# A decoder of two layers on one core: paired query and key projections, turned tangents and unrolled expert tiles

## The diff under test

In the opening, queries and keys are projected, taken from PSUM and squared for two batches at once (queries in the odd steps, keys in the even ones). GpSimd adds the two halves of the squares, so that each side needs one product against ones and not two. The second similarity product is gone: the tanh is taken from the lowered similarities (tokens by context), and TensorE turns it with three transposes just ahead of the pooling of that batch; the sigmoid reads the turned values from PSUM. In the last block, the loop is written out straight for 43 tiles, SyncE issues the loads and stores with 4, 3 and 3 buffers, the expert's number is read once per tile on TensorE ahead of its wait, and the gate product is announced before the up product is done.

```diff
+        qs = k.sb(s, "qs", [P, 2, C, 2 * T])
+        q2s = k.sb(s, "q2s", [P, 2, 2 * T])
...
+                def add_squares(p, n):
+                    src, out = ((q2, q2s), (k2, k2s))[n]
+                    pool.wait_ge(squared, p * 2 + n + 1)
+                    if p >= 2:
+                        pool.wait_ge(dist, 2 * (p - 1))
+                    nc.gpsimd.tensor_tensor(out[:, p % 2, :], src[:, p % 2, 0, :], src[:, p % 2, 1, :], ALU.add).then_inc(square_sums, 1)
...
-                def project_qk(b):
...
+                def project_pair(p, w, at, done):
...
+                            mm = nc.tensor.matmul(qk_ps[:, m * 2 * T:(m + 1) * 2 * T], w[:, c, m * P:(m + 1) * P],
+                                                  k.x_feat[:, c, p * 2 * T:(p + 1) * 2 * T], start=(c == 0), stop=(c == C - 1))
...
                 def distances(b):
...
-                    for c in range(C):
-                        nc.tensor.matmul(out, k.ones[:, 0:T], k2[:, lane, c, :], start=False, stop=False)
-                    for c in range(C):
-                        mm = nc.tensor.matmul(out, q2[:, lane, c, :], k.ones[:, 0:T], start=False, stop=(c == C - 1))
+                    pe.wait_ge(square_sums, (p + 1) * 2)
+                    nc.tensor.matmul(out, k.ones[:, 0:T], k2s[:, lane, cols], start=False, stop=False)
+                    mm = nc.tensor.matmul(out, q2s[:, lane, cols], k.ones[:, 0:T], start=False, stop=True)
...
                 def similarities(b):
...
-                    for j in range(KC):
-                        for c in range(C):
-                            mm = nc.tensor.matmul(simT_ps[0:KT, j * T:(j + 1) * T],
...
+                def turn_tanh(b):
+                    pe.wait_ge(tanhed, b + 1)
+                    if b:
+                        pe.wait_ge(sig_ready, b)
                     for j in range(KC):
+                        mm = nc.tensor.transpose(thT_ps[0:KT, j * T:(j + 1) * T], th[:, b % 4, j * KT:(j + 1) * KT], k.ident[0:T, 0:T])
...
                     if 0 <= i - 9 < NB:
+                        turn_tanh(i - 9)
                         pool_tokens(i - 9, sum(len(norms(j - 1)) for j in range(i)))
...
+                    nc.scalar.activation(th[:, b % 4, :], low[:, b % 2, :], ACT.Tanh, scale=-0.5,
+                                         bias=ab[0:T, 1, 1:2]).then_inc(tanhed, 1)
...
-TILES += TILES % 2
...
+            @block.sync
+            def _(sp):
...
+                for i in range(TILES + 7):
+                    if i < TILES:
+                        load(i)
+                    if 0 <= i - 2 < TILES:
+                        load_biases(i - 2)
+                    if 0 <= i - 7 < TILES:
+                        store(i - 7)
...
+                def project(j):
+                    e = expert[j % 4] = pe.value_load(tile_expert[0:1, j:j + 1], min_val=0, max_val=E - 1)
                     pe.wait_ge(x_kept, j + 1)
...
+                def project_out(j):
...
-                    e = pe.value_load(tile_expert[0:1, bass.ds(j, 1)], min_val=0, max_val=E - 1)
+                    e = expert[j % 4]
...
-                pipelined(pe, TILES, 4, body)
+                for i in range(1, TILES + 4):
...
```

More of the change, by code:

```diff
@@ L323, in phase_kernel_and_cluster_attention @@
         cvec = k.sb(s, "cvec", [T, D])
[L324 to L327, removed]
+        qs = k.sb(s, "qs", [P, 2, C, 2 * T])
+        ks = k.sb(s, "ks", [P, 2, C, 2 * T])
+        q2 = k.sb(s, "q2", [P, 2, C, 2 * T])
+        k2 = k.sb(s, "k2", [P, 2, C, 2 * T])
+        q2s = k.sb(s, "q2s", [P, 2, 2 * T])
+        k2s = k.sb(s, "k2s", [P, 2, 2 * T])
         vo = k.sb(s, "vo", [T, 4, D])
@@ L355, in phase_kernel_and_cluster_attention @@
         agg = spare(3036, KT, 2, KC, D)
-        th = spare(4572, KT, 4, KC, T)
-        sig = spare(5916, KT, 2, KC, T)
+        th = spare(4572, T, 4, NK)
+        sig = spare(6072, KT, 2, KC, T)
         qk_ps = k.ps(s, "qk_ps", [P, 512])
@@ L382, in phase_kernel_and_cluster_attention, with queries_at, keys_at @@
         SEL, AVG = 6, 3
+        PAIRS = NB // 2
+        def queries_at(i):
+            return [0] if i == 0 else [(i + 1) // 2] if i % 2 and i < NB - 1 else []
+        def keys_at(i):
+            return [i // 2] if i % 2 == 0 and i < NB else []
         def norms(i):
@@ L431, in _ @@
                                allow_small_or_imprecise_dtypes=True).then_inc(rank_made, 1)
+                def add_squares(p, n):
[4 more added lines that the diff above has]
+                    nc.gpsimd.tensor_tensor(out[:, p % 2, :], src[:, p % 2, 0, :], src[:, p % 2, 1, :], ALU.add).then_inc(square_sums, 1)
+                for p in range(PAIRS):
+                    add_squares(p, 0)
+                    add_squares(p, 1)
             @block.tensor
@@ L447, in make_weights @@
                     nc.tensor.matmul(sim_ps[:, 0:2], k.ones[0:1, :], ab_row[:, :], start=True, stop=True).then_inc(ab_spread, 1)
-                def project_qk(b):
+                def project_pair(p, w, at, done):
                     pe.wait_ge(w_loaded, 16 * 3)
[L451 to L455, removed]
-                            for c in range(C):
-                                mm = nc.tensor.matmul(qk_ps[:, (g + m) * T:(g + m + 1) * T], w[:, c, m * P:(m + 1) * P],
-                                                      k.x_feat[:, c, b * T:(b + 1) * T], start=(c == 0), stop=(c == C - 1))
-                    mm.then_inc(proj, 1)
+                    pe.wait_ge(feat_in[2 * p // GB], 16)
+                    if at:
+                        pe.wait_ge(qk_ready, at)
+                    for m in range(C):
+                        for c in range(C):
+                            mm = nc.tensor.matmul(qk_ps[:, m * 2 * T:(m + 1) * 2 * T], w[:, c, m * P:(m + 1) * P],
+                                                  k.x_feat[:, c, p * 2 * T:(p + 1) * 2 * T], start=(c == 0), stop=(c == C - 1))
+                    mm.then_inc(done, 1)
                 def project_v(b):
@@ L469, in project_v @@
                                               start=(c == 0), stop=(c == C - 1))
-                    mm.then_inc(proj, 1)
+                    mm.then_inc(v_proj, 1)
                 def distances(b):
-                    lane = b % 2
-                    pe.wait_ge(qk_ready, (b + 1) * 4)
+                    p, half = divmod(b, 2)
+                    lane, cols = p % 2, slice(half * T, half * T + T)
+                    pe.wait_ge(qk_ready, (p + 1) * 4)
                     if b:
@@ L530, in similarities @@
                                               start=(c == 0), stop=(c == C - 1))
+                    mm.then_inc(sims, 1)
+                def turn_tanh(b):
+                    pe.wait_ge(tanhed, b + 1)
                     if b:
-                        pe.wait_ge(tanhed, b)
+                        pe.wait_ge(sig_ready, b)
                     for j in range(KC):
-                        for c in range(C):
-                            mm = nc.tensor.matmul(simT_ps[0:KT, j * T:(j + 1) * T],
-                                                  ctx_feat[:, lane, c, j * KT:(j + 1) * KT], k.x_feat[:, c, b * T:(b + 1) * T],
-                                                  start=(c == 0), stop=(c == C - 1))
-                    mm.then_inc(sims, 1)
+                        mm = nc.tensor.transpose(thT_ps[0:KT, j * T:(j + 1) * T], th[:, b % 4, j * KT:(j + 1) * KT], k.ident[0:T, 0:T])
+                    mm.then_inc(th_turned, 1)
                 def pool_tokens(b, turned_before):
@@ L562, in _ @@
                     if 0 <= i - 9 < NB:
+                        turn_tanh(i - 9)
                         pool_tokens(i - 9, sum(len(norms(j - 1)) for j in range(i)))
-                    if i < NB:
-                        project_qk(i)
+                    for p in queries_at(i):
+                        project_pair(p, wq, 4 * p, q_proj)
+                    for p in keys_at(i):
+                        project_pair(p, wk, 4 * p + 2, k_proj)
                     if i == 0:
@@ L584, in _, with squares @@
             def _(act):
[L585 to L590, removed]
+                def squares(p, n):
+                    src, out, scale = ((qs, q2, 0.5), (ks, k2, 1.0))[n]
+                    act.wait_ge(qk_ready, p * 4 + n * 2 + 2)
+                    if p >= 2:
+                        act.wait_ge(square_sums, (p - 2) * 2 + n + 1)
+                    nc.scalar.activation(out[:, p % 2, :, :], src[:, p % 2, :, :], ACT.Square, scale=scale).then_inc(squared, 1)
                 def scores(b):
@@ L631, in sigmoid @@
                         half = den[:, b % 2, 1, j:j + 1]
-                        one = nc.scalar.activation(sig[:, b % 2, j, :], th[:, b % 4, j, :], ACT.Identity, scale=half, bias=half)
+                        one = nc.scalar.activation(sig[:, b % 2, j, :], thT_ps[0:KT, j * T:(j + 1) * T], ACT.Identity, scale=half, bias=half)
                     one.then_inc(sig_ready, 1)
@@ L644, in keep_turned @@
```

(152 more changed lines are left out.)

76 lines of the change are left out of this document (21 added, 55 removed).

## What the kernel has to compute

```python
# first block: attention on distances            # x: (16, 112, 256)
q, k, v = x @ Wq + bq, x @ Wk + bk, x @ Wv + bv
dist_sq = sum(q*q)[:, :, None] + sum(k*k)[:, None, :] - 2 * einsum('bqd,bkd->bqk', q, k)
x = layernorm(x + softmax(exp(-dist_sq)) @ v @ Wo + bo)
# second block: cluster attention                # ctx C: (16, 375, 256)
sim = sigmoid(beta + alpha * einsum('bkd,btd->bkt', C, X))
mask = one_hot(argmax(sim, axis=1))              # each token's best context row
agg = einsum('bkt,btd->bkd', sim * mask, X) + C
out_k = agg / (sum(mask, axis=-1) + 1)
x = layernorm(X + einsum('bkt,bkd->btd', sim, out_k))
...
# last block: 16 experts, top 2, plus a shared one, inner width 352
y = (silu(x @ w1[e] + b1[e]) * (x @ w3[e] + b3[e])) @ w2[e]
```

## The kernel as it stood

| what | value |
|---|---|
| median of 3 runs | 1845.13 us (1841.63 to 1848.57) |
| profiled execution, its own time | 1847.09 us |
| span of the profiled execution | 1845.3 us |
| TensorE busy over the span | 1642.2 us (89%) |
| TensorE busy in 0 to 250 us (opening) | 188.1 us of 250 |
| TensorE busy in 1700 to 1725 us (expert tiles) | 22.98 us of 25, granted clock 1.00 |
| granted clock in the opening, by stretches of 25 us | 0.80 to 1.00 |

### Profiler output for the unedited kernel

One profiled execution on the slowest core, in us unless ns is written; L12 is line 12 of the kernel. 1 busy time (PEld: TensorE's weight loads), 2 busy tenths in 40 slices (PEclk: granted clock), 3 DMA queues, 4 the chain that ended last, 5 costly groups with the idle time before them and its releaser, 6 DMA issues. The chain is left out here.

```text
span 1845.3 us, 23736 instructions
## 1 busy us (share of the span) xinstructions
PE 1642.2 (89%) x8075; PEld 997.3 (54%) x8076; DVE 795.5 (43%) x1843; ACT 704.5 (38%) x1417; POOL 101.0 (5%) x150
## 2 busy tenths in 40 slices
PE   6877879999999999998889999999977998899960
PEld 5755645565555555555445455555545554566640
DVE  3566744147338239246344343333351421333336
ACT  1434431127436436535644545544442110222220
POOL 0000000000100100100100000000000240000015
PEclk9899889999999999999989999999995999999985
DMA  9311201400000000100000000000005621344323
GB/s 283 135 53 60 84 26 68 175 1 1 1 0 1 1 0 1 63 1 17 17 10 13 13 9 18 9 18 1 1 1 184 214 82 48 102 133 129 127 91 107
DMA packets 57694, 106.11 MB, mean 58 GB/s; under 512 B 6074, under 2 KB 36493, under 8 KB 57598
## 3 DMA queue, kind: packets, MB, share of 16 engines
q1 hardware_dynamic: 35518, 70.09, 11.5%
q10 hardware_dynamic: 19008, 27.40, 4.8%
q0 software_dynamic: 3072, 7.34, 1.3%
HBM read 87.77 MB, written 17.04 MB: 57 GB/s over the span
## 5 line engine op out<-in xcount | busy, mean ns | idle before, releaser
L986 PE MATMUL c_ring<-arena 128*128 128x448 f32 x1024 | 391.8, 541 | 3.4 <-DVE arena L1495 3.4
L986 PEld LDWEIGHTS c_ring<-arena 128*128 128x128 f32 x1024 | 192.1, 190 | 186.5 <-issue 179.0
L1757 DVE TENSOR_REDUCE arena<-d_sc_ps 112x2 f32<-112x974 f32 x64 | 75.0, 1172 | 191.2 <-PE d_sc_ps L1130 191.2
L1092 PE MATMUL c_ring<-arena 128*122 128x512 f32 x256 | 123.8, 611 | 5.0 <-ACT arena L1366 5.0
L1076 PE MATMUL c_ring<-arena 128*128 128x487 f32 x256 | 119.1, 594 | 1.7 <-ACT arena L1343 1.7
L1279 ACT ACTIVATE arena<-c_ring,ffn_scale 128x448 f32<-128x448 f32 x64 | 40.2, 633 | 205.4 <-PE c_ring L986 205.3
L972 PE MATMUL c_ring<-x_feat,arena 128*128 128x448 f32 x256 | 100.8, 553 | 0.7 <-PEq L396 0.7
L1393 ACT ACTIVATE arena<-d_sc_ps,arena 112x487 f32<-112x487 f32 x128 | 84.6, 671 | 3.4 <-DVE arena L1757 3.4
L2272 PE MATMUL t_y_ps<-f_weights,t_aT 128*128 (+1 forms) x264 | 67.0, 389 | 12.9 <-issue 10.1
L2343 DVE TENSOR_TENSOR x_feat<-t_gate_ps,t_b 128x352 f32<-128x352 f32 x44 | 23.1, 525 | 125.7 <-PE t_up_ps L2255 78.7
L1142 PEld LDWEIGHTS d_sc_ps<-ident,arena 112*122 112x122 f32 x512 | 50.5, 141 | 47.7 <-issue 47.4
(11 more groups left out here) (325 smaller groups left out, 2683.2 us busy)
## 6 DMA issues: line engine op xcount, KB each, us to landing
t_b<-in_ffn_b ACTq DMA_DIRECT2D x44, 352.0 KB, 3.5
f_weights<-in_ffn_w SPq DMA_DIRECT2D x18, 704.0 KB, 8.0
arena<-in_ctx_tok SPq DMA_DIRECT2D x32, 375.0 KB
arena<-in_ctx_feat SPq DMA_DIRECT2D x16, 375.0 KB, 3.1
d_qk<-in_ctx_tok SPq DMA_DIRECT2D x16, 375.0 KB
sorted_x<-d_qk SPq DMA_DIRECT2D x11, 512.0 KB, 6.1
t_x<-sorted_x ACTq DMA_DIRECT2D x44, 128.0 KB, 3.0
sorted_y<-t_ys ACTq DMA_DIRECT2D x44, 128.0 KB, 3.3
```

The costliest lines, as they stand in the source:

```text
L986: mm = nc.tensor.matmul(ring[:, at, 0:GN], weight[:, c, o * P:(o + 1) * P], src[:, c, :], start=(c == 0), stop=(c == HC - 1))
L1092: mm = nc.tensor.matmul(ring[0:JT, at, :], kvin[:, lane, c, j * JT:(j + 1) * JT], wkv[:, c, INNER:2 * INNER], start=(c == 0), stop=(c == C ...
L1757: nc.vector.tensor_reduce(mx[:, lane, 2 * p:2 * p + 2], sim_ps[0:T, :, 0:NJ], AX.X, ALU.max, negate=True).then_inc(e_maxed, 1)
```

## A guess before measuring

The prediction took TensorE to be bound differently in the opening and the expert tiles. Savings of 20 us in the tiles and 14 us in the opening made 34 us, 1845 to 1811 us, with a range of 1790 to 1828.

## Timing with the edit

The kernel now needs 3.1% less time.

The changed kernel takes 1789.69 us (median of 4 runs, 1786.77 to 1791.12) against 1846.85 us for the kernel before (median of 4); the ratio is 0.9692, with a 95% interval of 0.9665 to 0.9718. That is 57 us less, where 34 us were forecast; the time lies just under the range's lower end.

What follows compares the result with a forecast made beforehand.

Steps and rivals of the forecast that it cites:

- 20 from the expert tiles: Expert tiles: 0.35 us off each of 43 tiles, 15 us, and the 44th tile dropped, 4.8 us; 20 us in all.
- 14 from the opening: Opening: 7 us for paired takes, 6 for fewer squares' passes, 4 for the second similarity product, less 3 for the clock.
- the term for the tiles: Expert tiles: one early read of the expert's number and transfers moved to SyncE save 0.35 us a tile, 15 us.
- The term of 4 us for the second similarity product: Opening: three transposes replace the product; mostly hidden behind VectorE's eT during attention, so 4 us from batches behind it.
- 7 and 6 less 3 for the clock: Opening: VectorE's paired takes save 7 us, halved squares' passes 6 us; a lower clock granted for longer costs 3 us.
- 0.46 and 0.4: Opening, savings multiplied by 16: 0.46 us from VectorE's paired takes, 0.4 us from halving the passes of the squares' products.
- the 3 us taken back: Opening: a thinner TensorE may be granted a lower clock for longer, which costs 3 us.
- The rival story: Lower clock and tangents' turn slow the opening, SyncE's queue delays rows and biases: about 1855 us; slower had chance 0.04.

## Afterwards

### Why the forecast had the direction and was too small

The forecast was 34 us less, 20 from the expert tiles and 14 from the opening; 57 us were measured.

**The main cause of the gain was not in the sum.** The two traces differ by 55.9 us, and 37.1 of them come from the expert tiles. The runs divide these 37.1 us into three steps:

- The old tiles with only the transfers moved from ScalarE to SyncE: 4.7 us (227.7 to 223.0).
- Those tiles written out straight, 43 and not 44, with the expert's number read once and the gate product announced before the up product is done, but still two buffers each and the old order of issues: 10.3 us more (to 212.8), of which the 44th tile is over 4.
- The deeper buffers and the new order of issues: 22.1 us more (to 190.6), the largest step. They let SyncE issue the rows early. With two buffers a row load was issued 3.5 to 3.9 us ahead of the turn of rows (the transposes that are its first use) in the kernel before, where it took about 3 us to land; in the changed kernel it is issued 15.5 to 15.8 us ahead.

A loop in itself cost little: with four tiles a round, deep buffers and the new order, 44 tiles took 4.6 us more, about the one tile. Three things stay open. Of the 22.1 us, 13.4 lie in seven long tiles beside loads of instructions, which straight code has and the loop hardly has, so the kernel before did not lose them in this way. From two buffers to deep ones in a loop, both with SyncE issuing, is 27.8 us (223.0 to 195.2), but there the announcement of the gate product and the place of the register reads changed too. And neither the early announcement nor the new order was tried alone.

**The step that failed** was the term for the tiles. It took 0.35 us off each, 15 us, for taking away the wait ahead of the output product, put down to a second read of the expert's number on TensorE and to copies that ScalarE, busy issuing, made late; the deeper buffers and the new order of the loads, which stood in the diff, got no term. The trace of the kernel before bears out that wait: between 1600 and 1760 us TensorE stood idle 9.0 us ahead of the output product and 1.8 us ahead of the gate product, and never ahead of the turn of rows. In the tiles that waited at the output product, every second one, ScalarE, behind its three issues, began its copies 1.4 to 1.6 us after the turn of rows, and the output product started 0.9 us after the last copy. But the wait was not worth its price. With only the issues moved to SyncE it was gone, and a tile took 4.66 us and not 4.76: TensorE then waited for late rows (1.9 us ahead of the turn, 6.7 us ahead of the gate product, between 1600 and 1740 us). The next wait stood close behind the first, and it took the earlier loads to remove it.

Put back into the changed kernel, the second read alone cost nothing that can be measured (ratio 0.9704, the changed kernel 0.9692), ScalarE as the issuer cost 9.4 us, and both together 7.5 us, the same within the noise. In neither of the two with ScalarE issuing did the wait ahead of the output product come back; the rows came late. There the copies were on time, since the early announcement starts ScalarE's SiLU 0.37 us ahead of the output product and not about 0.7 us behind it. So these runs do not say how the second read and the late copies shared the wait in the kernel before.

**Mis-sized:** 0.35 us a tile was 0.63 us (4.76 to 4.13). The pieces of the 37.1 us by another division: 42 tiles x 0.63 = 26.4, the 44th tile 4.8, and 5.7 for the fill (18.1 to 12.3 us), the time up to the first output product, which the sum left out. The idle time that the timeline shows, 0.45 us ahead of the output product, was smaller than the gap: from the start of the up product to that of the output product it was 1.79 us there and is 1.18 us without a wait, so 0.61 us. The up product's record lasts 1.35 us where the next product starts 1.18 us after it, so the first 0.17 us of a gap don't show as idle; starts against starts show all of it.

**The opening** gave 19.9 us in these two traces, where 14 were forecast; with the eight traces of the changed opening it is 15.3 to 23.1 us. The term of 4 us for the second similarity product, taken only from batches behind the attention, failed: with the product put back alone the opening took 10.1 us longer, and the batches behind the attention gained nothing (from the scores of batch 15 to the end of the opening 68.0 us before, 68.4 us after). The forecast took a wait for VectorE in one late step, with the projections over, for a property of all steps. In steps 7 to 15 the mix stood behind the product with its input ready 2.1 to 4.5 us earlier. The 9.8 us that are left are near the 10 us that the other terms came to (7 and 6 less 3 for the clock), but with openings that differ by 7.7 us this may be luck, and pairs and GpSimd's sums were not tried apart. In the steps with attention alone the period fell from 5.93 to 5.18 us, 0.75 us, by fewer squares' passes, wider projections and wider takes from PSUM; 0.86 us a step had been counted (0.46 and 0.4).

**The clock** went the way of the forecast: the granted clock of 0 to 225 us is 0.924 in the mean before, 0.888 after, and 0.931 with the second product put back. Several us go with it: the same changed opening took 231.2 us in a trace where that clock was 0.90, and 238.9 us in one where it was 0.88. Whether the 3 us taken back were right, no run tells. The rival story, a slower opening and late loads on SyncE's queue, did not come in the changed kernel, where that queue was early; with two buffers each and the old order it did bring the rows late.

### What to carry to other kernels

Removing the wait that a trace shows is worth its idle time only if no other wait stands close behind it. Measure the lead of every load (from its issue to its first use) against its landing time before pricing the instruction that stands idle: in the straight tiles with two buffers, a lead of 3.7 us over a landing of 3.5 us kept up in many tiles and lost in the rest, and some of what was lost showed up at the gate product behind the late turn. More buffers help only as far as the issue order lets them: with four row buffers, but each row load still behind a wait for a bias buffer in the same queue, the lead stayed at 3.7 to 4.6 us. And take a wait from each kind of step of a pipeline, not from one, before calling work hidden.

### What the runs showed of the hardware

Straight code loads instructions while it runs. The DMA queues between 1590 and 1720 us, of the changed kernel and of the kernel before (queue, kind: packets, MB, share of 16 engines):

```profile
q8 instruction: 6, 0.10, 0.3%
```

```profile
q8 instruction: 1, 0.02, 0.0%
```

The Trainium skill, "Runtime: NRT & Kernel Launch", section "Instruction fetch mechanics", says that the stream is refilled in blocks of 16 KiB; the trace agrees, one packet of 0.02 MB about every 21 us. With straight tiles and two buffers, each of the seven tiles of 5.2 to 8.2 us between 1590 and 1735 us holds a turn of rows that waited for its rows and starts 2.2 to 2.3 us after such a packet; in the changed kernel, with the same packets, no steady tile is over 4.22 us. That the packet makes the row load late is a reading of their order, not shown by a run.

The same section of the Trainium skill warns that a taken branch stalls the fetch when its target lies outside the current two pages, and gives this as one reason why kernels prefer full unrolling. Here the loop of four tiles a round ran at the straight tiles' 4.21 us, so no such stall shows.
